# Reordering VectorE's and ScalarE's work at the start of a slotted attention and expert kernel

**Profiler page.** How to read it: one execution, slowest core, us unless ns; L and a number is a source line. 1 busy time by engine, 2 the same in 40 slices (tenths; PEclk the granted TensorE clock), 3 DMA queues, 4 the chain that set the end, 5 groups by cost and what they waited for, 6 DMA issues and landing times.

```text
span 427.8 us, 5642 instructions
## 1 busy us (share of the span) xinstructions
PE 395.3 (92%) x2032; PEld 195.2 (46%) x2032; DVE 314.0 (73%) x566; ACT 206.8 (48%) x403; POOL 36.5 (9%) x60
## 2 busy tenths in 40 slices
PE   2159988899999999999999999999999999999996
PEld 1038843344454444444445444444444444444442
DVE  5999799999866897679656898679647555544555
ACT  5974586567558334445458334442244332233232
POOL 3550003213200000101100000100100000000000
PEclk9999999999999999999999999999999999999999
DMA  7824531336000010000000010000000010000001
GB/s 243 276 71 133 168 98 66 98 116 214 3 2 0 2 49 0 2 0 1 2 1 2 0 51 0 1 2 1 2 0 2 0 49 2 1 2 0 0 2 49
DMA packets 11452, 18.23 MB, mean 43 GB/s; under 512 B 1184, under 2 KB 7328, under 8 KB 11424
## 3 DMA queue, kind: packets, MB, share of 16 engines
q1 hardware_dynamic: 11136, 17.83, 12.8%
q10 hardware_dynamic: 288, 0.04, 0.1%
HBM read 15.77 MB, written 2.10 MB: 42 GB/s over the span
## 4 chain that ended last, share of the span: by engine, by line
PE 77%; DVE 16%; issue 2%; ACT 2%; DMA 1%; POOL 1%; DVEq 0%; POOLq 0%
PE ps_gate L771 25%; PE ps_up L771 25%; PE ps_acc L796 24%; DVE h_lo L436 3%; DVE G L522 2%; DVE hidden L582 2%; DVE w_lo L574 2%; DVE G L516 2%; DVE G L511 2%; DVE hidden L589 1%; DMA x_nat<-in_x 1%; PE ps_h L734 1%; DVE G L526 1%; PE ps_h L742 1%; PE ps_h L752 1%
## 5 line engine op out<-in xcount | busy, mean ns | idle before, releaser
L334 ACT ACTIVATE hidden<-ps_gate 128x512 f32<-128x512 f32 (+1 forms) x104 | 58.5, 564 | 190.3 <-PE ps_gate L771 190.1
L582 DVE TENSOR_TENSOR hidden<-hidden,ps_up 128x512 f32<-128x512 f32 (+1 forms) x104 | 66.8, 645 | 97.1 <-PE ps_up L771 85.7
L771 PE MATMUL ps_gate<-xn_hi,w_hi 128*128 128x512 f16 (+1 forms) x208 | 75.9, 365 | 2.2 <-DVE xn_lo L535 1.6
L796 PE MATMUL ps_acc<-h_hi,w_hi 128*128 128x512 f16 x192 | 72.8, 379 | 4.4 <-DVE h_lo L436 3.4
L771 PE MATMUL ps_gate<-xn_hi,w_lo 128*128 128x512 f16 (+1 forms) x208 | 76.0, 365 | 0.0
L771 PE MATMUL ps_gate<-xn_lo,w_hi 128*128 128x512 f16 (+1 forms) x208 | 76.0, 365 | 0.0
L771 PE MATMUL ps_up<-xn_hi,w_hi 128*128 128x512 f16 (+1 forms) x208 | 75.9, 365 | 0.0
L771 PE MATMUL ps_up<-xn_lo,w_hi 128*128 128x512 f16 (+1 forms) x208 | 75.9, 365 | 0.0
L771 PE MATMUL ps_up<-xn_hi,w_lo 128*128 128x512 f16 (+1 forms) x208 | 75.8, 365 | 0.0
L796 PE MATMUL ps_acc<-h_hi,w_lo 128*128 128x512 f16 x192 | 72.8, 379 | 0.0
L796 PE MATMUL ps_acc<-h_lo,w_hi 128*128 128x512 f16 x192 | 72.8, 379 | 0.0
(11 more groups left out here) (112 smaller groups left out, 352.5 us busy)
## 6 DMA issues: line engine op xcount, KB each, us to landing
w_stage<-in_weights SPq DMA_DIRECT2D x24, 384.0 KB, 3.0
x_nat<-in_x SPq DMA_DIRECT2D x8, 256.0 KB, 5.4
ctxT<-in_ctx SPq DMA_DIRECT2D x8, 256.0 KB, 5.7
xT<-in_xt SPq DMA_DIRECT2D x8, 256.0 KB, 6.1
out_y<-xT SPq DMA_DIRECT2D x8, 256.0 KB, 2.1
gate_w<-in_gate ACTq DMA_DIRECT2D x1, 32.0 KB, 2.8
par<-in_params ACTq DMA_DIRECT2D x1, 4.0 KB, 2.4
```

Source lines behind the costliest of these rows:

```text
L334: nc.scalar.activation(hidden[:, n % HRING, columns(half)], ps_gate[:, e % 2, 0:width(half)], ACT.Silu, scale=GU_UNSCALE).then_inc(silu_re ...
L582: nc.vector.tensor_tensor(h, h, ps_up[:, e % 3, 0:width(half)], ALU.mult).then_inc(prod_ready, 1)
L771: last = nc.tensor.matmul(acc, w[:, j, col], xx[:, kh, tok], start=(kh == 0 and i == 0), stop=(kh == KH - 1 and i == 2))
L796: last = nc.tensor.matmul(ps_acc[:, m, :], w[:, j, col], h[:, n % SRING, :], start=(j == 0 and i == 0), stop=(j == NJ - 1 and i == 2), ski ...
```

**Old kernel.**

- median of 3 runs: 429.55 us (429.28 to 429.67)
- the profiled execution: 429.59 us, span 427.8 us
- TensorE (PE) busy: 395.3 us, 92%
- VectorE (DVE) busy: 314.0 us, 73%
- ScalarE (ACT) busy: 206.8 us, 48%
- GpSimd (POOL) busy: 36.5 us, 9%
- granted TensorE clock: full in all slices
- chain that ended last: PE 77%, DVE 16%, issue 2%, ACT 2%, DMA 1%, POOL 1%

**Computes.**

```python
x = x + tanh(g_xattn) * wkv(layernorm(x), ctx)      # 16 sequences of 128 tokens, 256 channels
h = layernorm(x)                                    # 2048 tokens
logits = h @ gate_weight.T                          # 32 experts
topv, topi = top_k(softmax(logits), 8)              # normalised, cut at 0.05, normalised again -> combine
for w_gu, w_d, c_e in experts:                      # 32 experts of inner width 96
    g, u = split(h @ w_gu.T)
    acc += (silu(g) * u) @ w_d.T * c_e
x = x + tanh(g_ffn) * acc
```

**Change tried.**

`act_high` for units 0, 1 and 2 goes to slots -3, -2 and -1, and `weight_high` for units 8 and 9 to slots -6 and -5. On VectorE the first scan of pair 2 stands ahead of the first routing and the second in slot -5; `dve_h` of units 0 and 1 stands in slots -4 and -3 and their `dve_low` in -3 and -2; `dve_low` of unit 2 stands in slot 0; `dve_weight_low` of units 13 and up stands one slot later. The transposes, statistics, norm and splitting of pair 2 stand one slot later on their engines. The evacuation of a group stands in the slot of its last unit instead of the first of the next group.

```diff
--- before.py
+++ after.py
@@ -196,6 +196,19 @@
             if m < 0:
                 return m + OPEN, 1
             return (m + LEAD, None) if OPEN <= m + LEAD < NU else None
+
+
+        def cast_at(m):
+            if m < 2:
+                return {-3: 0, -2: 1, -1: 2}.get(m)
+            return m + 1 if m + 1 < NU else None
+
+
+        def low_at(m):
+            for j in range(OPEN, NJ):
+                if j not in POOL_LOWS and m == (j - 9 if j < 11 else j - 8):
+                    return j
+            return None
 
         def columns(half):
             return slice(0, GTOK) if half is None else slice(half * PTOK, (half + 1) * PTOK)
@@ -391,23 +404,25 @@
                     act_exp(act, p)
                 if m == -3:
                     act_comb(act, 0)
+                if m in (-6, -5):
+                    weight_high(act, OPEN + 6 + m)
                 if (g := routed_at(m, 3)) is not None:
                     act_comb(act, g)
                 if (unit := projected_at(m)) is not None:
                     act_silu(act, *unit)
-                if 0 <= m + 1 < NU:
-                    act_high(act, m + 1)
-                if (p := pair_at(m, 15, 13, 21)) is not None:
+                if (n := cast_at(m)) is not None:
+                    act_high(act, n)
+                if (p := pair_at(m, 16, 13, 21)) is not None:
                     act_norm2(act, p)
-                if (p := pair_at(m, 16, 14, 22)) is not None:
+                if (p := pair_at(m, 17, 14, 22)) is not None:
                     act_x_high(act, p)
-                if (p := pair_at(m, 12, 10, None)) is not None:
+                if (p := pair_at(m, 13, 10, None)) is not None:
                     act_stats2(act, ch, p)
                 if (p := pair_at(m, None, -7, -5)) is not None and p > 3:
                     act_stats1(act, ch, p)
                 if (p := pair_at(m, None, -1, 0)) is not None and p > 3:
                     act_norm1(act, p)
-                if OPEN <= m + 10 < NJ:
+                if OPEN + 2 <= m + 10 < NJ:
                     weight_high(act, m + 10)
 
 
@@ -470,7 +485,7 @@
                 if (p := pair_at(m, 9, None, 16)) is not None and p < 4:
                     pool.wait_ge(sums_ready, KH * p + 3)
                     pool_weight_low(pool, 12 if p == 2 else 19)
-                if (p := pair_at(m, 12, 10, 19)) is not None:
+                if (p := pair_at(m, 13, 10, 19)) is not None:
                     pool_scale2(pool, ch, p)
 
 
@@ -661,36 +676,39 @@
             dve_values(dve, ch, 2, 0)
             dve_values(dve, ch, 2, 1)
             dve_prod(dve, 7, 0)
+            dve_scan(dve, ch, 2, 0)
             dve_route_weights(dve, ch, 0)
             for m in range(-OPEN, NU):
-                if m > 0 and m % NJ == 0:
-                    dve_evacuate(dve, m // NJ - 1)
                 if (g := routed_at(m, 0)) is not None:
                     dve_route_logits(dve, ch, g)
-                if (p := pair_at(m, 17, 15, 23)) is not None:
+                if (p := pair_at(m, 18, 15, 23)) is not None:
                     dve_x_low(dve, p)
-                if m == -1:
-                    dve_low(dve, 0)
                 if (unit := projected_at(m)) is not None:
                     dve_prod(dve, *unit)
-                if m == -1:
-                    dve_low(dve, 1)
-                if 2 <= m + 1 < NU:
+                if m in (-4, -3):
+                    dve_h(dve, m + 4)
+                if m in (-3, -2):
+                    dve_low(dve, m + 3)
+                if 3 <= m + 1 < NU:
                     dve_low(dve, m + 1)
+                if m >= 0 and m % NJ == NJ - 1 and m + 1 < NU:
+                    dve_evacuate(dve, m // NJ)
                 if (g := routed_at(m, 0)) is not None:
                     dve_route_weights(dve, ch, g)
                 if m == 1 - OPEN:
                     dve_route_spread(dve, ch, 0)
                 if (g := routed_at(m, 1)) is not None:
                     dve_route_spread(dve, ch, g)
-                if OPEN <= m + 9 < NJ and m + 9 not in POOL_LOWS:
-                    dve_weight_low(dve, m + 9)
+                if (j := low_at(m)) is not None:
+                    dve_weight_low(dve, j)
+                if m == 0:
+                    dve_low(dve, 2)
                 if (p := pair_at(m, None, 2, 9)) is not None:
                     dve_values(dve, ch, p, 0)
                     dve_values(dve, ch, p, 1)
-                if (p := pair_at(m, 1, 3, 11)) is not None:
+                if (p := pair_at(m, None, 3, 11)) is not None:
                     dve_scan(dve, ch, p, 0)
-                if (p := pair_at(m, 6, 4, 12)) is not None:
+                if (p := pair_at(m, 1, 4, 12)) is not None:
                     dve_scan(dve, ch, p, 1)
                 if (p := pair_at(m, 7, 5, 13)) is not None:
                     dve_sums(dve, ch, p, 0)
@@ -705,7 +723,7 @@
                     dve_residual(dve, p)
                 if (p := pair_at(m, None, None, 19)) is not None:
                     dve_stats2(dve, ch, p)
-                if 0 <= m + 3 < NU:
+                if 2 <= m + 3 < NU:
                     dve_h(dve, m + 3)
             dve_evacuate(dve, NG - 1)
 
```

**After the run.** The edit saved 0.88% of the run time.

The changed kernel takes 425.64 us, the median of 6 runs (425.44 to 426.26), against 429.55 us; the ratio is 0.9912 with a 95% interval of 0.9900 to 0.9925. That is 3.9 us less. The profiled execution of the changed kernel took 425.95 us with a span of 424.1 us, 3.7 us less than before. The granted TensorE clock is full throughout in both.

A forecast was written before the change was run, and what follows sets the result against it. TensorE bounds the kernel; about 3.3 us of waits between 55 and 80 us and 1.0 us at evacuations give 4.3 us, plus a little, minus 1.4 us at worst. Forecast 425.1 us, range 423.8 to 426.8.

The forecast's parts named there:

- TensorE is the bound, and only its waits can be given back: Whole kernel: TensorE runs nearly without gaps from 55.4 us; only its waits on VectorE, 3.4, 1.4 and 1.0 us, can go.
- the waits given back between 55 and 80 us: TensorE between 55 and 80 us: of about 4.3 us idle, about 3.3 us go.
- VectorE is the limit from 55 to 80 us, so the scan of 1.23 us taken out of that stretch is a gain for TensorE: VectorE, busy 24.35 of 25 us there, is the limit; one scan of 1.23 us at 58.88 moves out of it.
- The low part of 2.14 us stays, with 0.7 us of waiting: VectorE's low part at 64.99 still takes 2.14 instead of 0.69 us while GpSimd works, leaving some 0.7 us of waiting.
- The first down product no longer waits 1.05 us: Combine multiplications and low parts of units 0 and 1 fill VectorE's gaps at 51 to 54 us, lifting that 1.05 us wait.
- A later slot for pair 2's transposes lifts the 1.0 us wait on the residual: Transposing pair 2 one slot later removes TensorE's 1.0 us wait, because the residual's own place stays.
- The evacuation before the next group's projection gives 1.0 us: Evacuating in the last unit's slot puts its 1.40 us 2.6 us ahead of the next down product; both waits go, 1.0 us.
- Early high parts of two weights could hold up TensorE through their loads: Weights 8 and 9, at 46 to 48 us: waiting for loads holds TensorE back over 5 us, giving 430.5 us; slower 0.02.

**Why the prediction came out right in time and partly wrong in its reasons.**

The main cause of the gain is that TensorE, which bounds the kernel, no longer stands in several waits on VectorE. Behind the opening the changed kernel's trace gains 4.1 us: 1.2 us at the first down product, 0.4 at that of unit 2, 0.85 at that of unit 3, 1.3 before the transposes of pair 2 and 1.3 at the two evacuations, less 0.8 lost before the transposes of pair 3 and 0.2 just ahead of them, whose cause is open. (A unit is 128 inner columns, a pair is two sequences; each unit's hidden values are split into a high and a low part.)

The longest of these waits, 1.64 us for the low part of unit 3, came from a collision of VectorE with GpSimd. The low part took 2.14 us, because GpSimd's weight part of unit 11 had started 0.05 us ahead of it; in the changed kernel the low part starts 0.02 us ahead of GpSimd and takes 0.68 us. Holding GpSimd back in the kernel before, with nothing else changed, gave 428.27 us against 429.58, and TensorE's wait there fell to 0.18 us. In the changed kernel it fell only to 0.80 us, because ScalarE sets it now.

- **TensorE is the bound, and only its waits can be given back.** Right. TensorE's busy time stayed (395.3 and 394.9 us), and the span is shorter by 3.7 us through the waits alone. Forecast were 4.3 us in all and a little more (425.1 us), measured 3.9. That the sum came out so near is in part luck. By the traces the waits given back between 55 and 80 us were worth 3.8 us where 3.3 were forecast, and those at the evacuations 1.3 where 1.0 was, since a wait costs more than its idle time (below); and 1.0 us lost around pair 3's transposes, which the forecast does not have, took most of the surplus back.
- **VectorE is the limit from 55 to 80 us, so the scan of 1.23 us taken out of that stretch is a gain for TensorE.** Wrong as a cause of its own. With the scans alone put back the kernel took 425.35 us, no more than with them moved: VectorE stands 1.84 us before unit 8's product for ScalarE, and the scan fits in it. The step that failed was to take the fullest engine for the limit without following ScalarE. Its two table loads of 1.28 us, exponentials and three weight operations run without a gap up to the silu at 63.13 us. In the kernel before, too, that silu ended only 0.1 us before VectorE's product began; what VectorE cost TensorE there was almost all the collision.
- **The low part of 2.14 us stays, with 0.7 us of waiting.** Wrong in mechanism, near in size by luck. TensorE waits 0.80 us there, but for ScalarE's silu; the low part itself is short. Of the 0.80 us, 0.73 us can be put down to the change itself (an estimate, not run: from the high part of unit 2 to the silu ScalarE took 5.68 us instead of 4.95): it set the high part of weight 10 behind ScalarE's wait of 2.27 us instead of ahead of it. Which of VectorE and GpSimd goes first hangs on whether VectorE has slack. GpSimd is released by a step of VectorE's own program behind the low part, and it starts 0.65 us after the silu's end in all seven traces with that release. VectorE's product starts 0.03 us after the silu where VectorE waits for it, and then the low part is first; it starts 0.11 us after it where VectorE is still busy, and then GpSimd is first. With the scans put back alone, or the combine multiplications and the first high and low parts alone, VectorE still has slack (0.58 and 1.11 us of waiting for ScalarE), and the time changes by -0.3 and +0.4 us. With both put back it has none, the low part takes 2.14 us, and the kernel takes 427.68 us, 2.0 us more. The parts do not add up.
- **The first down product no longer waits 1.05 us.** Right: with the combine multiplications and the high and low parts of the first units put back, exactly that wait returned. Its worth was overstated: 0.4 us in time and 0.7 us by the traces instead of 1.05, because ScalarE's silu makes TensorE wait for the rest again at unit 3.
- **A later slot for pair 2's transposes lifts the 1.0 us wait on the residual.** Wrong. The residual is the step that adds pair 2's attention to x. With the transposes back in their old slot the wait was 0.17 us and the kernel took 424.83 us, 0.8 us less than the changed one. By the traces it was the low part of weight 13: before, it stood ahead of the residual with 0.87 us from its start to the next instruction, now behind it, which answers to 1.04 falling to 0.17. This is not shown: it was read from the traces and not run by itself. The later slot did harm that the prediction missed: pair 3's transposes also wait for pair 2's low part, which now came behind pair 3's residual, and TensorE stood 1.13 us there instead of 0.32. That was the missed term of the sum.
- **The evacuation before the next group's projection gives 1.0 us.** Right, a little small: with the evacuation put back alone the kernel took 426.79 us, 1.15 us more, with two waits of 0.50 us. The summing passes behind it did not come too late.
- **Early high parts of two weights could hold up TensorE through their loads.** They did not: no wait of ScalarE on a load shows between 42 and 58 us. The wait of 0.27 us at unit 2's down product stays away even with the scans, the combine multiplications and the first high and low parts all put back, so it probably went with the early high parts of these two weights; that is read from the traces and was not run alone.

A rule of the Trainium skill bears on the collision ("SBUF — State Buffer", section "SBUF: two separate sides"): VectorE and GpSimd have a pair of ports in common, taken exclusively by whoever starts first, for the whole instruction, also where the VectorE instruction has two inputs from SBUF and the GpSimd instruction reads SBUF. The traces agree. Both instructions read two SBUF tensors, and the low part ended 0.55 us after GpSimd's 1.64 us were over, at 67.13 against 66.58; with GpSimd second it was GpSimd that took 2.18 us; the reciprocal, with one input, kept its 1.75 us beside GpSimd.

What remains open: of the 4.1 us that the trace gains behind the opening, the runs gave back 2.2 us (scans and combine multiplications together) and 1.3 us (evacuation), and won 0.6 us more where pair 2's transposes went back. That leaves 1.2 us assigned by reading alone: 0.87 us to the place of weight 13's low part, some 0.3 us to the early high parts of weights 8 and 9.

**What to carry to other kernels.**

Follow every engine's queue through the changed stretch, not only the one that was full: after the fix another engine may set the same wait, and the work that a reorder puts behind an engine's own wait lengthens its chain. Where an elementwise pass on VectorE and one on GpSimd are released by nearly the same event, give the order an explicit wait, since a difference of 0.05 us decided over 1.45 here. When a step is put later, look at everything that waits for its semaphore, not only at its own wait.

**What was not expected of the hardware.**

- The order of two starts 0.02 to 0.05 us apart decided which engine was held: 2.14 us on VectorE or 2.18 us on GpSimd, instead of 0.68 and 1.64.
- A wait of TensorE cost more than its recorded idle time. Products follow each other at 0.22 us while one is recorded as 0.38 us long, so a wait of 1.05 us put the products behind it 1.21 to 1.22 us later, and two of 0.50 us put the end back by 1.33 us.
- The opening, which is the same in all these kernels up to 41 us, differs between profiled executions: unit 2's first gate product started between 33.1 and 34.4 us. What makes it differ is not known. Small differences are therefore better read behind it, from the traces, than from single times.
